# Two graph-attention layers: the value product between a slot's transposes, and filler tasks in other slots

**Profile.** One profiled execution on the slowest core, in us unless ns is written; L12 is line 12 of the kernel. 1 busy time (PEld: TensorE's weight loads), 2 busy tenths in 40 slices (PEclk: granted clock), 3 DMA queues, 4 the chain that ended last, 5 costly groups with the idle time before them and its releaser, 6 DMA issues. The chain is left out here.

```text
span 3806.9 us, 73749 instructions
## 1 busy us (share of the span) xinstructions
PE 3455.6 (91%) x22304; PEld 2606.0 (68%) x22304; DVE 2048.9 (54%) x5674; ACT 2183.3 (57%) x5133; POOL 1389.4 (36%) x1722
## 2 busy tenths in 40 slices
PE   7999999999999969999999968988888888888886
PEld 5766767667667658888888856666656565656664
DVE  3444545445455535555555545565656565656665
ACT  4555655555565534444444436666666666666665
POOL 2343333333333410111111114554545454545555
PEclk9999999999999989999999989999999999999999
DMA  2011111121111121111111121111111111111100
GB/s 94 20 65 38 37 38 37 38 73 37 38 37 37 34 98 58 58 61 54 59 58 66 50 88 42 37 37 38 37 38 37 38 37 38 37 38 37 37 18 26
DMA packets 103353, 175.74 MB, mean 46 GB/s; under 512 B 4288, under 2 KB 83392, under 8 KB 102976
## 3 DMA queue, kind: packets, MB, share of 16 engines
q1 hardware_dynamic: 102976, 171.21, 13.1%
HBM read 120.86 MB, written 37.75 MB: 42 GB/s over the span
## 5 line engine op out<-in xcount | busy, mean ns | idle before, releaser
L349 ACT ACTIVATE a_probs<-a_neg_s,a_neg_max 128x512 f32<-128x512 f32 x1280 | 914.4, 718 | 640.6 <-DVE a_neg_max L469 638.2
L469 DVE CUSTOM_DVE_ANT_0 a_neg_s<-a_sc,a_adj 128x512 f32<-128x512 f32 x1280 | 808.6, 687 | 270.4 <-PE a_sc L672 234.6
L263 POOL TENSOR_SCALAR a_probs<-a_probs,a_row_inv,a_row_keep 128x512 f32<-128x512 f32 x768 | 581.1, 769 | 737.6 <-DVE a_row_inv L482 737.5
L683 PE MATMUL a_tp<-a_ident,a_probs 128*128 128x128 f32 x5120 | 722.9, 282 | 118.2 <-ACT a_pt L358 97.6
L683 PEld LDWEIGHTS a_tp<-a_ident,a_probs 128*128 128x128 f32 x5120 | 578.9, 143 | 348.8 <-issue 140.1
L358 ACT ACTIVATE a_pt<-a_tp 128x512 f32<-128x512 f32 x960 | 563.0, 587 | 226.9 <-PE a_tp L683 226.8
L263 POOL TENSOR_SCALAR a_probs<-a_probs,a_row_inv 128x512 f32<-128x512 f32 x512 | 351.6, 701 | 788.2 <-DVE a_row_inv L482 788.1
L672 PE MATMUL a_sc<-a_k_t,a_q_t 32*128 32x512 f32 (+1 forms) x2560 | 484.1, 645 | 38.1 <-issue 37.5
L695 PE MATMUL a_rb<-a_pt,a_v 128*32 128x256 f32 (+1 forms) x5120 | 441.3, 387 | 15.7 <-ACT a_pt L358 14.5
L695 PEld LDWEIGHTS a_rb<-a_pt,a_v 128*32 128x32 f32 (+1 forms) x5120 | 230.0, 121 | 295.6 <-issue 190.6
L869 ACT ACTIVATE ff_tanh<-ff_ring,ff_b_half 128x512 f32<-128x512 f32 x192 | 132.2, 689 | 410.5 <-PE ff_ring L1014 410.5
(11 more groups left out here) (106 smaller groups left out, 5826.2 us busy)
## 6 DMA issues: line engine op xcount, KB each, us to landing
a_adj<-in_adj_dram SPq DMA_DIRECT2D x32, 1024.0 KB, 7.9
a_x_in<-in_x_dram SPq DMA_DIRECT2D x16, 768.0 KB, 6.2
a_y<-in_x_dram SPq DMA_DIRECT2D x16, 768.0 KB, 4.7
attended_dram<-a_y SPq DMA_DIRECT2D x16, 768.0 KB, 3.6
ff_a_in<-attended_dram SPq DMA_DIRECT2D x16, 768.0 KB, 4.4
ff_a_res<-ff_a_in SPq DMA_DIRECT2D x16, 768.0 KB, 3.5
ff_x_res<-in_x_dram SPq DMA_DIRECT2D x16, 768.0 KB, 4.5
layer_dram<-ff_y SPq DMA_DIRECT2D x16, 768.0 KB, 3.6
```

The costliest lines, as they stand in the source:

```text
L263: pool.tensor_scalar(out=place, in0=place, scalar1=row_inv[:, n % 2, k:k + 1], scalar2=row_keep[:, n % 2, k:k + 1] if L.guard else 1.0, op ...
L349: act.activation(probs[:, (4 * n + k) % PR], neg_s[:, (4 * n + k) % NR], ACT.Exp, scale=-1.0, bias=neg_max[:, n % 2, k:k + 1], accum_out=r ...
L469: dve.tensor_tensor_reduce(out=neg_s[:, (4 * n + k) % NR], in0=sc[:, k], in1=adj_sb[par][:, t], scale=-L.adj_factor, scalar=3.0e38, op0=AL ...
L683: last = pe.transpose(tp[:, k % 2, c * P:(c + 1) * P], probs[:, (4 * n + k) % PR, c * P:(c + 1) * P], ident[:])
```

**Starting point.**

| what | value |
|---|---|
| time, median of 3 | 3809.87 us (3808.54 to 3812.22) |
| profiled execution, its own time | 3808.73 us |
| its span | 3806.9 us |
| TensorE busy | 3455.6 us, 91% |
| ScalarE busy | 2183.3 us, 57% |
| DVE busy | 2048.9 us, 54% |
| POOL busy | 1389.4 us, 36% |

**Task.**

```python
# layer 0: 8 heads of 48, then a feed-forward of width 1536
scores = jnp.einsum('bhqd,bhkd->bhqk', q, k) * scaling + attn_bias[:, None]
attn = jax.nn.softmax(scores, axis=-1)
ctx = jnp.einsum('bhij,bhjd->bhid', attn, v)
x = _rmsnorm(x + ctx @ wo + bo, alpha1, gamma1)
x = _rmsnorm(x + jax.nn.silu(x @ w1 + b1) @ w2 + b2, alpha2, gamma2)
# layer 1: 12 heads of 32; bias = adj + adj
scores = jnp.einsum('bqhd,bkhd->bhqk', q, k) * scale + bias
row_nonzero = jnp.any(scores != 0, axis=-1, keepdims=True)
p = jnp.nan_to_num(jax.nn.softmax(jnp.where(row_nonzero, scores, -jnp.inf), axis=-1))
out = jnp.einsum('bhqk,bkhd->bqhd', p, v) @ Wo.T + bo
# each layer's output is added to its input and layer-normed
x = _layernorm(x + layer(x, adj))
```

**Change tried.** In the last layer (`between` is true where a product comes only in every second slot) the value product of a slot moves from before the four transposes to between the second and the third, and that slot's fillers all follow the fourth. ScalarE and DVE take their matching steps in the new order; in the last layer ScalarE's third and fourth exponentials come ahead of the product's eviction, and DVE's two inversions come earlier. The tables that give fillers and statistics their slots change in both layers.

```diff
@@ -30,6 +30,8 @@
         self.NPV = 2 * self.NT
         self.UP = 2 // self.sets
         self.UG = 2 * self.UP
+
+        self.between = self.UP == 2
 
     def at(self, n, k):
 
@@ -167,6 +169,10 @@
                 return [(0, m)] if before else []
             return [(before, m)] if m is not None and not (first and before) else []
 
+        def middle(i, s):
+
+            return 0 if L.between and products(i, s) else 1
+
         def fillers(i, s):
 
             first, last = ends(i)
@@ -395,16 +401,23 @@
                         exp_of(i, s, 1)
                     if old:
                         transposed_out(b, n, 1)
-                    for before, m in products(i, s):
-                        ctx_out(i - 1 if before else i, m, bank(("pv", m, s)))
-                    for task in fill[:1]:
-                        filler(*task, s)
+                    mid = middle(i, s)
+                    if not L.between:
+                        for before, m in products(i, s):
+                            ctx_out(i - 1 if before else i, m, bank(("pv", m, s)))
+                        for task in fill[:mid]:
+                            filler(*task, s)
                     if s < NU:
                         exp_of(i, s, 2)
                         exp_of(i, s, 3)
+                    if L.between:
+                        for before, m in products(i, s):
+                            ctx_out(i - 1 if before else i, m, bank(("pv", m, s)))
+                        for task in fill[:mid]:
+                            filler(*task, s)
                     if old:
                         transposed_out(b, n, 2)
-                    for task in fill[1:]:
+                    for task in fill[mid:]:
                         filler(*task, s)
                     if L.guard and s == L.stats["adj"] and not last:
                         adj_sums(i + 1, 1 - par)
@@ -542,17 +555,22 @@
                     if s < NU:
                         for k in range(4):
                             sum_scores(i, par, s, k)
+                    mid = middle(i, s)
+                    if L.between and s < NU:
+                        inverses(i, s, 0)
                     for before, m in products(i, s):
                         ctx_out(i - 1 if before else i, m, bank(("pv", m, s)))
-                    for task in fill[:1]:
+                    for task in fill[:mid]:
                         filler(*task, s)
-                    if s < NU:
+                    if not L.between and s < NU:
                         inverses(i, s, 0)
+                    if L.between and s < NU:
+                        inverses(i, s, 1)
                     if old:
                         transposed_out(b, n, 3)
-                    if s < NU:
+                    if not L.between and s < NU:
                         inverses(i, s, 1)
-                    for task in fill[1:]:
+                    for task in fill[mid:]:
                         filler(*task, s)
                     if not first:
                         for part in L.stats["finish_parts"].get(s, ()):
@@ -697,6 +715,10 @@
                                          stop=(c == QT - 1))
                 last.then_inc(pv_full, 1)
 
+            def weigh_slot(i, par, s):
+                for before, m in products(i, s):
+                    weigh(i - 1 if before else i, 1 - par if before else par, m, claim(i, par, ("pv", m, s)))
+
             def task(kind, b, n, bank):
                 if kind == "x":
                     x_tile(b, n, bank)
@@ -717,17 +739,20 @@
                     fill = fillers(i, s)
                     if s < NU:
                         score(i, s)
-                    for before, m in products(i, s):
-                        weigh(i - 1 if before else i, 1 - par if before else par, m, claim(i, par, ("pv", m, s)))
+                    if not L.between:
+                        weigh_slot(i, par, s)
                     if old:
                         transposed(b, n, 0)
                         transposed(b, n, 1)
-                    for kind, of, idx in fill[:1]:
+                    if L.between:
+                        weigh_slot(i, par, s)
+                    mid = middle(i, s)
+                    for kind, of, idx in fill[:mid]:
                         task(kind, of, idx, claim(i, par, (kind, idx, s)))
                     if old:
                         transposed(b, n, 2)
                         transposed(b, n, 3)
-                    for kind, of, idx in fill[1:]:
+                    for kind, of, idx in fill[mid:]:
                         task(kind, of, idx, claim(i, par, (kind, idx, s)))
 
             for kind, n in prologue:
@@ -1046,15 +1071,15 @@
             batch(B - 1, True)
 
 
-FIRST_FILL = {0: [("q", 3), ("k", 3)], 1: [("o", 0), ("o", 1)], 2: [("o", 2), ("o", 3), ("x", 0), ("x", 1), ("x", 2)],
+FIRST_FILL = {0: [("q", 3), ("k", 3)], 1: [("o", 0), ("o", 1), ("x", 0)], 2: [("o", 2), ("x", 1), ("o", 3), ("x", 2)],
               3: [("q", 0), ("k", 0)], 4: [("q", 1), ("v", 0)], 5: [("k", 1), ("v", 1)], 6: [("q", 2), ("v", 2)],
               7: [("k", 2), ("v", 3)]}
 FIRST_STATS = {"squares": {2: (0, 1), 3: (2, 3)}, "finish_parts": {3: ("spread",), 5: (0, 1)}, "pow": 4, "finish": 6,
                "bias": 7, "tail": {1: (0, 1), 2: (2, 3)}, "finish_order": ("spread", 0, 1)}
-LAST_FILL = {0: [("q", 2), ("o", 0)], 1: [("o", 1)], 2: [("k", 2), ("o", 2)], 3: [("z", 2), ("o", 3)],
-             4: [("x", 0), ("x", 1), ("x", 2), ("q", 0)], 5: [("k", 0)], 6: [("z", 0), ("v", 0)], 7: [("v", 1)],
-             8: [("q", 1)], 9: [("k", 1)], 10: [("z", 1), ("v", 2)], 11: [("v", 3)]}
-LAST_STATS = {"adj": 5, "finish_parts": {2: (0,), 4: (1,), 5: ("spread",)}, "pow": 5, "finish": 6, "bias": 10,
+LAST_FILL = {0: [("q", 2), ("o", 0)], 1: [("o", 1)], 2: [("k", 2), ("o", 2)], 3: [("x", 0), ("x", 1)],
+             4: [("o", 3), ("x", 2), ("z", 2)], 5: [("q", 0)], 6: [("k", 0), ("v", 0)], 7: [("v", 1)],
+             8: [("q", 1), ("z", 0)], 9: [("k", 1)], 10: [("v", 2)], 11: [("v", 3), ("z", 1)]}
+LAST_STATS = {"adj": 7, "finish_parts": {3: (0,), 5: (1,), 6: ("spread",)}, "pow": 6, "finish": 7, "bias": 11,
               "tail": {0: (0, 1), 2: (2, 3)}, "finish_order": (0, 1, "spread")}
 
 
```

**After the run.** New time over old: 0.9734, so faster.

The kernel takes 3706.0 us (median of 4, 3703.8 to 3716.6) against 3809.2 us: ratio 0.9734, 95% interval 0.9713 to 0.9754, so 103 us less. The forecast was 3724 us. The profiled execution of after took 3716.6 us, the longest of the four.

A forecast was written before the change was run, and what follows sets the result against it. TensorE was taken to set the last layer's pace, busy 1234.4 of 1440.0 us. Terms 46 + 33 + 43 - 37 - 15 = 70 us, some 78 over the layer, plus perhaps 8 in the first, gave 3724 us, range 3660 to 3795.

The forecast's parts named there:

- the side that was forecast: Whole kernel: faster, chance 0.86; within 0.2% had 0.05 and slower 0.09.
- the two ways that the prediction had named: Last layer: a gain must come from TensorE's gaps and from the clock that falls after them.
- The waits of q for its inputs and of the row-sum product for POOL vanish: Last layer, 2200 to 3640 us: whole tasks placed ahead of q and the row-sum product remove 45.7 us of waits.
- takes half of the transposes' waits for ScalarE, 33 us: Last layer: work after the last transposes of all slots but slot 10 removes half of 65.4 us.
- pays 37 us in the product slots: Last layer: fourth transposes wait 0.4 us, six times in each of 16 batches, costing about 37 us.
- 15 us behind POOL's output scaling: Last layer: scaling moved from slot 6 to 7 may delay slot 9's first transposes, 1 us a batch.
- The clock gives back half of what it lost, 43 us: Last layer, 2200 to 3640 us: TensorE's clock regains half of the 86 us its missing 6% costs.
- The first layer gains 8 us: First layer: its input transposes, now apart, are worth perhaps 8 us more.

**Why the prediction was right, and where its terms were off.**

The time came out in the range and on the side that was forecast, by 103 us where 86 had been summed. The main cause is the last layer's new tables, which say in which slot each filler task and each statistic stands: alone they take 96 us off (3715.6 us). They work in the two ways that the prediction had named. With the tables alone the waits of q for its inputs and of the row-sum product for POOL, 48.8 us, are gone, and TensorE idles 50 us less in all; and it is busy 42.5 us less for the same matmuls, at a granted clock of 0.98 instead of 0.95.

Three moves in the tables were tried apart. Row-sum products placed late gave 29 us, input transposes spread over two slots 26 us, and ScalarE's sums over `adj` moved from behind slot 5 to behind slot 7 gave 23 us on top of the late row-sum products and 20 us within the full tables. That is 78 of the 96; the remaining 18 us come when the moves are together, or lie in the spread of the runs, and were not taken apart. The traces show one cost that the single moves have and the full tables do not: the transposes' waits for POOL, 16.1 us in before, are 45.2 us with late row-sum products alone and 34.9 us with spread input transposes alone, but 13.7 us with the full tables.

Step by step:

- *The waits of q for its inputs and of the row-sum product for POOL vanish: 46 us in the window.* So they did: 48.8 us over the layer. But 15.0 us came back, a term that the sum did not have: in the new order the second input transpose waits up to 1.0 us for the bank of the product ahead of it to be emptied. With the old order put back this wait is gone (0.9 us ahead of all input transposes).
- *The new order takes half of the transposes' waits for ScalarE, 33 us, and pays 37 us in the product slots and 15 us behind POOL's output scaling: a small cost.* The total agrees with the runs: with the old order put back under the new tables the kernel took 3702.7 us against 3706.0, no difference beyond the intervals; the order on the old tables cost 16 us. The terms do not. Against the old order under the same tables the new one takes 26.8 us off the waits for ScalarE, where 33 less 37 is a loss of 4 us. The price in a product slot was too high: the fourth transposes wait 0.19 to 0.45 us in four of a batch's six product slots, with no wait listed in the other two, where 0.4 us was set for each. The price behind POOL was about right: 1.45 us in slot 9 of a batch, and 10.9 us more over the layer than in the old order.
- *The clock gives back half of what it lost, 43 us.* With the tables alone TensorE was busy 42.5 us less; that it is so near is luck in part, as the half was a guess. With the new order as well it was only 16.8 us less, in a trace of the longest of four executions (3716.6 us, median 3706.0), so for the whole change this term missed by 26 us. Slot 9 has part of it: behind the wait for POOL the transposes and the product took 4.63 us in one batch and 3.33 us in the next. The clock was low there in six batches of the trace, which makes about 8 us (an estimate, 6 times 1.3 us). Where the rest went is open.
- *Nothing was said of ScalarE's sums over `adj`.* They hold ScalarE for 2.9 us at a point where before had only a short task between the transposes of the next slot. In slot 6 of before the transposes behind the row-sum product waited 1.16 and 0.53 us for ScalarE; with that product moved away, the wait there was still 1.39 us, and it went only when the sums moved. The move is worth 20 to 23 us, and the sum had nothing for it.
- *The first layer gains 8 us.* With its table alone the kernel took 3792.7 us, 19 us less than before; 10.6 us of waits ahead of the input transposes are gone there. The two layers' gains alone, 96 and 19 us, come to 115 us; together, in the old order, they took 106 us off, a difference that the intervals leave room for.

So the sum held partly by luck, as its errors offset each other. From before to after TensorE idles 65 us less in the last layer, where the terms for waits come to 46 + 33 - 37 - 15 = 27 us (in a window 5% shorter), and it is busy 17 us less, where 43 us was forecast.

**What to carry to other kernels.**

Here one engine was busy nine tenths of the time, and the gain of 96 us lay in which task stands beside which wait. It is worth trying to give each short dependent task a long neighbour, and to move long blocks on the feeding engines (here 2.9 us on ScalarE, 6.5 us on POOL) ahead of a slot that has one; moved alone, one task can also bring out another wait, as late row-sum products brought 29 us of waits for POOL. A wait named in the profile is put down to the engine that ended it; look on that engine's own timeline for what held it, before the wait is credited to the task that stands next to it. An order that removes one wait by giving up the cover of another has to be priced with both.

**What the runs showed of the hardware.**

In these traces TensorE's clock fell behind waits of 0.5 to 1.7 us, but not each time. In the trace of after, first the stretch of slots 6 to 8, then the one behind slot 9's wait for POOL, then the same place a batch later (columns as in the windows above):

```profile
2753.77:2772.10 18.33, 17.30 (x132) 12.47 (x128) 12.05 (x44) 14.73 (x40) 10.93 (x14) 1.00 0.01 2
2776.10:2780.60 4.50, 4.45 (x40) 2.70 (x40) 1.77 (x8) 3.74 (x10) 3.67 (x5) 0.62 0.61 182
2869.90:2874.40 4.50, 4.40 (x50) 3.03 (x51) 2.05 (x9) 4.33 (x12) 3.64 (x5) 1.00 0.50 178
```

The granted clock is 1.00, the 2.4 GHz level, while TensorE is busy 17.3 of 18.3 us. Behind waits of 0.53 and 1.45 us it averages 0.62 of that, between this level and the 1.2 GHz one; behind waits of 0.53 and 1.44 us a batch later it stays at 1.00. In this trace it was 0.62 at that place in six batches and 1.00 in the five between them, so the length of these two waits does not settle whether the clock falls; what else does is not shown.

In before the clock fell behind the input transposes: after a wait of 1.72 us the q matmuls took up to 0.63 us each, at a clock of 0.55 from 2788.10 to 2791.90 us.

```profile
2788.10 0.54 PE L632 MATMUL a_rb<-a_at_h,a_wq_h 128*128 128x512 f32 x1 [1.72 <-DVE a_at_l L439]
2788.44 0.62 PE L633 MATMUL a_rb<-a_at_l,a_wq_h 128*128 128x512 f32 x1
2788.86 0.63 PE L634 MATMUL a_rb<-a_at_h,a_wq_l 128*128 128x512 f32 x1
```

In after, a slot later and with no wait right ahead, they took 0.39 to 0.40 us behind the first, at a clock of 1.00:

```profile
2750.42 0.48 PE L650 MATMUL a_rb<-a_at_h,a_wq_h 128*128 128x512 f32 x1
2750.74 0.39 PE L651 MATMUL a_rb<-a_at_l,a_wq_h 128*128 128x512 f32 x1
2750.97 0.40 PE L652 MATMUL a_rb<-a_at_h,a_wq_l 128*128 128x512 f32 x1
```

The Trainium skill's page Perfetto Trace Analysis, section Matmul Optimizations, says that the matmul engine scales its power with how much it is used, so that matmuls should come back to back in batches. By that rule a gap can cost more than its length, and the tables alone agree: 42.5 us of busy time went with 50 us of idle time. With the new order as well it was 17 us with 65.
